# Two maxima of a query tile in neighbouring PSUM buffers, reduced by one DVE instruction

**Profiler page.** How to read it: one execution, slowest core, us unless ns; L and a number is a source line. 1 busy time by engine, 2 the same in 40 slices (tenths; PEclk the granted TensorE clock), 3 DMA queues, 4 the chain that set the end, 5 groups by cost and what they waited for, 6 DMA issues and landing times.

```text
span 4138.4 us, 58856 instructions
## 1 busy us (share of the span) xinstructions
PE 3896.9 (94%) x21408; PEld 1861.6 (45%) x21408; DVE 2868.3 (69%) x5862; ACT 2321.2 (56%) x4121; POOL 757.1 (18%) x832
## 2 busy tenths in 40 slices
PE   6898999999979999999999999999999999999997
PEld 3444444445434444444444444444444445544442
DVE  6687486676756767757777658776587675776773
ACT  2565455655546555665556655666456654566665
POOL 2212111122110231102211122111221013111100
PEclk8899999999989999999999999999999999999999
DMA  6343232343222422333332422324242342212210
GB/s 190 73 85 88 50 65 46 72 90 67 43 42 54 90 51 42 53 63 88 43 52 44 77 69 42 52 52 83 63 52 42 65 89 53 38 31 26 30 19 11
DMA packets 159185, 246.93 MB, mean 60 GB/s; under 512 B 32177, under 2 KB 83633, under 8 KB 157617
## 3 DMA queue, kind: packets, MB, share of 16 engines
q1 hardware_dynamic: 152272, 225.60, 29.4%
q0 software_dynamic: 6144, 16.79, 1.6%
q10 hardware_dynamic: 480, 0.79, 0.1%
HBM read 96.01 MB, written 44.83 MB: 34 GB/s over the span
## 4 chain that ended last, share of the span: by engine, by line
PE 78%; DVE 5%; DMA 4%; ACT 4%; issue 4%; SPq 3%; POOL 2%; POOLq 0%; DVEq 0%; ACTq 0%
PE pv L934 17%; PE bank L915 16%; PE bank L946 13%; PE bank L1069 5%; PE bank L1059 5%; PE bank L1006 5%; PE bank L1051 3%; PE bank L1043 2%; PE bank L995 2%; PE bank L1035 2%; DVE maxes L1263 2%; ACT prob L1126 2%; PE bank L968 2%; DMA out<-acc 1%; SPq L840 1%
## 5 line engine op out<-in xcount | busy, mean ns | idle before, releaser
L1126 ACT ACTIVATE prob<-bank 128x512 f32<-128x512 f32 (+1 forms) x3264 | 1801.3, 589 | 1312.6 <-PE bank L915 1298.7
L1263 DVE TENSOR_REDUCE maxes<-bank 128x1 f32<-128x512 f32 (+3 forms) x3264 | 2001.6, 672 | 462.3 <-PE bank L946 342.0
L915 PE MATMUL bank<-qstack,kstack 99*128 99x512 bf16 (+3 forms) x3584 | 1125.1, 364 | 81.0 <-DVE maxes L1263 37.8
L946 PE MATMUL bank<-kstack,qstack 96*128 96x512 bf16 (+3 forms) x3584 | 1010.0, 362 | 46.6 <-DVE maxes L1263 31.7
L934 PE MATMUL pv<-prob,values 128*17 128x512 f32 (+3 forms) x7168 | 872.9, 559 | 46.2 <-POOL prob L1673 29.5
L915 PEld LDWEIGHTS bank<-qstack,kstack 99*128 99x128 bf16 x3584 | 313.5, 98 | 867.4 <-ACT prob L1126 315.5
L946 PEld LDWEIGHTS bank<-kstack,qstack 96*128 96x128 bf16 x3584 | 337.5, 98 | 466.6 <-DVE maxes L1263 114.2
L1673 POOL TENSOR_SCALAR_AFFINE_SELECT prob<-prob 128x512 f32<-128x512 f32 x256 | 164.6, 653 | 805.8 <-ACT prob L1126 805.6
L934 PEld LDWEIGHTS pv<-prob,values 128*17 128x17 f32 x7168 | 119.6, 96 | 383.0 <-issue 187.2
L1059 PE MATMUL bank<-normT,wexp 128*128 128x256 f32 x1024 | 262.3, 380 | 3.8 <-ACT prob L1126 2.7
L1069 PE MATMUL bank<-wcon,hid 128*128 128x256 f32 x1024 | 255.2, 382 | 4.3 <-ACT hid L1198 3.1
(11 more groups left out here) (181 smaller groups left out, 3241.4 us busy)
## 6 DMA issues: line engine op xcount, KB each, us to landing
qstack<-part SPq DMA_DIRECT2D x384, 128.0 KB, 5.8
kstack<-part SPq DMA_DIRECT2D x378, 128.0 KB, 6.3
w_tile<-in_expert_w SPq DMA_DIRECT2D x120, 384.0 KB, 3.0
x_tile<-sorted_x SPq DMA_DIRECT2D x120, 128.0 KB, 3.1
sorted_y<-y_tile SPq DMA_DIRECT2D x120, 128.0 KB, 1.7
acc<-in_x SPq DMA_DIRECT2D x8, 1024.0 KB, 5.7
x_scratch<-acc SPq DMA_DIRECT2D x32, 256.0 KB, 2.1
acc<-x_scratch SPq DMA_DIRECT2D x8, 1024.0 KB, 4.8
```

Source lines behind the costliest of these rows:

```text
L915: m = pe.matmul(bank[:, k * (HALF - c0):(k + 1) * (HALF - c0)], c.kstack[slot][0:SROWS + MROWS, head, kt * P:(kt + 1) * P], c.qstack[slot] ...
L946: m = pe.matmul(bank[:, k * width:(k + 1) * width], c.qstack[slot][0:SROWS, head, t * P:(t + 1) * P], c.kstack[slot][0:SROWS, head, half * ...
L1126: act.activation(c.prob[step_ % 2][:, j + 1 - many:j + 1, c0:HALF], bank[:, 0:many * (HALF - c0)].rearrange("p (m w) -> p m w", m=many), A ...
L1263: dve.tensor_reduce(c.maxes[n % 2][:, half, j + 1 - many:j + 1, t], bank[:, 0:many * width].rearrange("p (m w) -> p m w", m=many), AX, ALU ...
```

**Starting point.**

- time, median of 3: 4136.56 us (4136.32 to 4137.43)
- the profiled execution's own time: 4140.15 us
- its span: 4138.4 us
- granted TensorE clock, mean: 0.973 of full speed
- TensorE matmul (PE) busy: 3896.9 us, 94%
- TensorE weight load (PEld) busy: 1861.6 us, 45%
- VectorE (DVE) busy: 2868.3 us, 69%
- ScalarE (ACT) busy: 2321.2 us, 56%
- GpSimd (POOL) busy: 757.1 us, 18%
- chain of work that ended last: PE 78%, DVE 5%, DMA 4%, ACT 4%
- PE busy in the stretch from 3700 to 4000 us, all second layer: 296.21 of 300 us, granted clock 1.00
- DVE busy in the same stretch: 218.47 of 300 us

**Computes.**

```python
x = L0_attn_encodings                                  # [8, 1024, 256]
xn = _layernorm(x)
x = x + _L0_attn_ref(xn, ...) + _L0_ffn_ref(xn, ...)
xn = _layernorm(x)
x = x + _L1_attn_ref(xn, ...) + _L1_ffn_ref(xn, ...)
return x

# inside _L0_attn_ref
scores = jnp.einsum('bhki,bhqi->bhkq', k, q) / math.sqrt(HS)
scores = jnp.where(mask, scores, jnp.float32(NEG_INF))
prob = jax.nn.softmax(scores, axis=2)                  # over the keys
# inside _L1_attn_ref
sc = jnp.einsum('bhqd,bhkd->bhqk', q * gh, k) / jnp.sqrt(jnp.asarray(dh, x.dtype))
at = jax.nn.softmax(sc, axis=-1)
```

**Patch.** A tile is `paired` when it has more than 512 keys: every query tile of the second layer (8 a head) and query tiles 6 and 7 of the first. (Tiles 4 and 5 of the first layer have over 512 keys too, and stay as they were.) For a paired tile the stage `max` stands once instead of twice. It takes two neighbouring banks, which must be banks 0 and 1, 2 and 3, or 4 and 5; both matmuls write there without a wait between them, and one `tensor_reduce` goes over 512 + width columns. Six banks are declared as three double tensors for it. The scheduler counts a pair as two of the four banks of the maxima, and begins it only when both banks of a place are free; a single stage still takes the bank that came free first. In the second layer `max_join` becomes a copy. All of the order is made anew by the same scheduler.

```diff
+def paired(n, t):
+    return layer(n) == 1 or t >= 6
+
+def banks_of(kind, args):
+    if kind == "max":
+        return 2 if paired(args[0], args[2]) else 1
+    return 1
...
 def first_stages(n):
-    tiles = [(max_width(n, t, half), t, half) for t in range(TT) for half in range(2) if max_width(n, t, half) > 0]
+    tiles = [(max_width(n, t, half), t, half) for t in range(TT) for half in range(2)
+             if max_width(n, t, half) > 0 and not (paired(n, t) and half == 0)]
...
-    return together(width) * width / HALF
+    return together(width) * width / HALF + banks_of(kind, args) - 1
...
             held = self.held[pool]
-            free = [self.free(held[-HOLD[pool]])] if len(held) >= HOLD[pool] else [0.0]
-            free.append(min(self.free(was) for was in self.user))
+            most = HOLD[pool] + 1 - banks_of(kind, args)
+            free = [self.free(held[-most])] if len(held) >= most else [0.0]
+            free.append(self.place(kind, args)[0])
...
+    def place(self, kind, args):
+        many = banks_of(kind, args)
+        return min((max(self.free(self.user[b + i]) for i in range(many)), b) for b in range(0, N_BANK + 1 - many, many))
...
-                b = min(range(N_BANK), key=lambda x: self.free(self.user[x]))
...
+                b = self.place(kind, args)[1]
+                many = banks_of(kind, args)
...
+                self.user[b:b + many] = [(kind, args)] * many
+                self.held["fill" if kind in FILLS else kind] += [(kind, args)] * many
...
-        self.bank = [bank(f"bank{i}") for i in range(N_BANK)]
+        self.twin = [ctx.enter_context(nc.psum_tensor(f"bank{i}", [P, 2 * HALF], F32)) for i in range(N_BANK // 2)]
+        self.bank = [self.twin[i // 2][:, i % 2 * HALF:(i % 2 + 1) * HALF] for i in range(N_BANK - 1)] + [bank(f"bank{N_BANK // 2}")]
...
+            if paired(n, t):
+                pe.matmul(bank[:], c.qstack[slot][0:SROWS, j, t * P:(t + 1) * P], c.kstack[slot][0:SROWS, j, 0:HALF],
+                          start=True, stop=True)
+                bank = c.bank[o.bank[kind, args] + 1]
...
+            if paired(n, t):
+                dve.tensor_reduce(c.maxes[n % 2][:, 0, j, t:t + 1], c.twin[o.bank[kind, args] // 2][:, 0:HALF + width], AX, ALU.max,
+                                  negate=True).then_inc(s["dve_max"], 1)
+                n_max += 1
+                continue
...
+            else:
+                dve.tensor_copy(c.negmax[:].rearrange("p (h t) -> p h t", h=QH),
+                                c.maxes[n % 2][:, 0, :, :]).then_inc(s["dve_join"], 1)
```

More of the change, by code:

```diff
@@ L477, in put @@
             if i == 0 and kind != "product":
-                b = min(range(N_BANK), key=lambda x: self.free(self.user[x]))
-                self.bank[kind, args], self.bank_before[kind, args] = b, self.user[b]
-                self.user[b] = (kind, args)
-                self.held["fill" if kind in FILLS else kind].append((kind, args))
+                b = self.place(kind, args)[1]
+                many = banks_of(kind, args)
+                self.bank[kind, args] = b
+                self.bank_before[kind, args] = [x for x in dict.fromkeys(self.user[b:b + many]) if x is not None]
+                self.user[b:b + many] = [(kind, args)] * many
+                self.held["fill" if kind in FILLS else kind] += [(kind, args)] * many
         if i < pieces - 1:
@@ L679, in freed @@
     def freed(self, kind, args):
[L681 to L687, removed]
+        out = {}
+        for was in self.bank_before[kind, args]:
+            if was[0] == "qk" and layer(was[1][0]) == 0:
+                was = ("qk_rest", was[1])
+            for sem in {"score": ("act_exp",), "max": ("dve_max",)}.get(was[0], ("act_fill", "dve_fill")):
+                if (sem, *was) in self.value:
+                    out[sem] = max(out.get(sem, 0), self.value[(sem, *was)])
+        return tuple(out.items())
 SEMS = ["weights_first", "weights_fly", "weights_rest", "x_in0", "x_in1", "stored0", "stored1", "cleared", "scattered", "tile_in", "tile_out", "gathered",
@@ L940, in tensor_program @@
             slot, width = n % SLOTS, max_width(n, t, half)
-            if (t, half) == (0, 0) and j == ends(width)[0]:
+            if t == 0 and j == ends(width)[0]:
                 pe.wait_ge(s[f"stack_in{slot}"], 192 * (n // SLOTS + 1))
@@ L1268, in vector_program @@
             n, = args
-            dve.memset(c.maxes[n % 2][:, 1, :, 0:4], BIG).then_inc(s["dve_init"], 1)
+            dve.memset(c.maxes[n % 2][:, 1, :, 0:4], BIG)
+            dve.memset(c.maxes[n % 2][:, 1, :, 6:8], BIG).then_inc(s["dve_init"], 1)
         elif kind == "max_join":
@@ L1274, in vector_program @@
                 dve.wait_ge(s["dve_init"], o.after("dve_init", "max_init", n))
-            dve.tensor_tensor(c.negmax[:].rearrange("p (h t) -> p h t", h=QH), c.maxes[n % 2][:, 0, :, :],
-                              c.maxes[n % 2][:, 1, :, :], ALU.min).then_inc(s["dve_join"], 1)
+                dve.tensor_tensor(c.negmax[:].rearrange("p (h t) -> p h t", h=QH), c.maxes[n % 2][:, 0, :, :],
+                                  c.maxes[n % 2][:, 1, :, :], ALU.min).then_inc(s["dve_join"], 1)
+            else:
+                dve.tensor_copy(c.negmax[:].rearrange("p (h t) -> p h t", h=QH),
+                                c.maxes[n % 2][:, 0, :, :]).then_inc(s["dve_join"], 1)
         elif kind == "max_turn":
```

**Estimate beforehand.** The prediction took TensorE to bound the kernel where the change acts. A loss of 32 us in the second layer's periods, less 8 us from VectorE's smaller backlog, gave 4160 us, with a range of 4100 to 4235.

**Outcome.** Run time stayed within half a per cent, up by 0.31%.

The changed kernel takes 4150.07 us (median of 6 runs, 4146.15 to 4160.4), the kernel before 4136.62 us beside it. The ratio is 1.0031, 95% interval [1.0017, 1.0046]: slower by 0.3%, or 13 us. The profiled execution is the fastest of the six, and the one before (4140.15 us) was 3.5 us above its median, so the spans show only 6 of the 13 us (4144.4 us against 4138.4).

What follows compares the result with a forecast made beforehand.

Steps and rivals of the forecast that it cites:

- TensorE bounds the kernel and its matmuls stay the same: Second layer: TensorE busy 296 of 300 us at full clock, VectorE 218; the change only shortens VectorE's work.
- 1024 columns take 1214 ns, 0.15 us less than two reductions, so VectorE loses 190 us: VectorE's reductions for maxima, both layers: 0.15 us saved on each of 1280 pairs, about 190 us in all.
- Little of that is on the path, some 8 us: TensorE's 70 us of waits for maxima: the smaller VectorE backlog gives back 11%, some 8 us.
- Aligned places leave often only one pair in flight; a pair then costs 1.85 us: PSUM banks: scattered holding often leaves one pair in flight, costing 1.85 us against 1.24 us for two singles.
- The stream of maxima falls behind in the second layer, 1 us for each of its 32 periods: Second layer, near each period's end only maxima are left: 1 us lost in each of 32 periods, 32 us.
- The strongest way to the other side: Two pairs nearly always in flight, half of TensorE's 70 us of waits gone: about 4102 us; faster by over 0.2%: 0.35.

**Why the prediction was right in its direction, partly by luck, and only in part in its reasons.**

The change made the kernel 0.3% slower (4150.07 against 4136.62 us, 13 us; the prediction had 4160, a loss of 24). **The loss comes with the new stages and the order that the scheduler makes for them, not with the wide instruction, and its sign is that of the order that came out.** With the new order kept and each pair reduced by two instructions as before, the kernel took 4158.96 us, ratio 1.0046: the loss is all there without the wide instruction. Nor is the 0.3% a fixed price of the new stages. With one scheduling constant moved from 0.35 to 0.36 us in both kernels, the kernel before took 4156.65 us and the changed one 4119.13; with 0.34 they took 4120.78 and 4172.73. Changed against before is thus +0.3%, -0.9% and +1.3% in three pairs of orders. The means of the ratios are 1.0000 and 1.0024, a difference that three such pairs can't tell from nothing. That the kernel became slower, as forecast, was luck to this extent: at 0.36 the same change made it faster.

What happened in the measured pair can be read from TensorE's waits. Its idle time rose from 241.4 to 250.0 us. In that sum one wait of 21.7 us is missing, and some 30 us of others have come: 15.7 more for GpSimd's causal masks (29.5 to 45.2), 8.8 more for the join of the maxima, the rest in small pieces. In the long wait the DMA of a period's maxima stood behind an expert tile's loads and the stack's twelve DMAs in SyncE's list. With that one entry moved ahead, the kernel before took 4122.71 us, ratio 0.9962. Such waits are not peculiar to one order: all three orders without pairs have them (22.3, 50.6 and 27.6 us), and all orders with pairs nearly lack them (8.2 us at most). Why pairs do away with them was not isolated.

Point by point:

- *TensorE bounds the kernel and its matmuls stay the same.* Right: busy 3896.9 us before, 3894.4 after.
- *1024 columns take 1214 ns, 0.15 us less than two reductions, so VectorE loses 190 us.* The instruction's time was right (1218 ns), the sum was not: VectorE's busy time fell by 66 us, and by 73.5 us where hardly more than the instruction differs, 0.06 us for each of the 1280 pairs. The term was mis-sized because neighbouring reductions overlap: ten singles took 6.19 us, 0.62 each and not 0.68, a spacing that the prediction itself used further on, and three pairs in a row took 3.48 us, 1.16 each and not 1.22.
- *Little of that is on the path, some 8 us.* Not contradicted: with the wide and with the narrow reductions in the same order the ratios differ by 0.15%, or 6 us, but their intervals overlap.
- *Aligned places leave often only one pair in flight; a pair then costs 1.85 us.* The state occurs, the reason given for it failed. Of the second layer's 1024 pairs, 651 had their first matmul begun before the previous pair's reduction had ended, so two were in flight; the other 373 came alone. Letting pairs begin at any bank left this as it was (649), and brought 0.7% in time with one lag and cost 0.3% with the other.
- *The stream of maxima falls behind in the second layer, 1 us for each of its 32 periods.* The place and the sign were right, the size was too large, and the sum left out what else the order changes. In the second layer's periods TensorE's waits for maxima rose from 10.6 to 24.1 us, and all its idle time other than for the maxima's DMA from 41.4 to 61.4, 20 us or 0.6 us a period (7.5 and 20 us with the other two lags). The total of the layer hides it, 63.1 us before and 61.8 after, since the wait of 21.7 us had stood there. The first layer's periods and the start, which the prediction left out, gave another 10 us. (The second layer's periods average 68.5 us in the trace, not 65, so the stream had a little more room than the prediction gave it.)
- *The strongest way to the other side: nothing lost at the banks and half of the waits for maxima gone, 4102 us.* These waits did not shrink in sum, 77.8 us before and after. A faster time did come with another order (4119.13 us), but there they were 81.6 us; that order has less idle time elsewhere and less time at the half clock.

The prediction didn't ask what a new order does by itself. The list of waits of the kernel before held the sign of it: a single wait of 21.7 us for a DMA, 0.5% of the span, which hangs on one place in one list.

Still open is why orders with pairs have more idle time apart from the maxima's DMA, 238 to 260 us against 201 to 219 with the three lags. The waits for the masks are 16 to 22 us of it at equal lag, those for maxima in the second layer 10 to 15. That two halves take and free their banks together, and that coarser stages leave the scheduler less to put between two products, are both possible; neither was isolated, since the wide reduction in the old order did not run.

**What to carry to other kernels.**

Where a program's scheduler places every stage, a change of one stage's length changes the order of all, and the time moves by what a new order is worth: here the kernel without pairs took from 0.4% less to 0.4% more than its own first order with no instruction changed, and the kernel with pairs from 0.5% less to 0.9% more. Measure that scatter first, by a small move of one scheduling constant in both kernels, and take a change's effect from several pairs of orders, or from a kernel that keeps the new order and undoes the instruction. Look at long single waits in the list of waits, above all for a DMA that stands late in the list of the engine that issues it: taking one of 21.7 us away brought 0.4%, while 66 us less of work for an engine with slack brought nothing that is clear of the noise. And read waits by stage: a total that stays at 77.8 us can hide one layer's waits more than doubled.

**What the runs showed of the hardware that was not expected.**

- TensorE's granted clock is at its lower level (1.2 of 2.4 GHz) mostly around and after its longer waits, and orders differ in this as much as in idle time. In the kernel before, the granted clock fell to 0.50 during the wait of 21.7 us, at 1215.7 us, and rose again at 1239.6, when TensorE was back at work since 1234.6. With the lag of 0.36 us the kernel before has 188.0 us of busy time at the lower level and the changed one 132.2; half of the difference, 28 us, is some 70% of the 40 us between their spans. With half of this time taken off, TensorE's work is the same within 11 us in eleven kernels. The Trainium skill, page "TensorE: Matmul & The Clock Gate", section "Terms", puts the penalty at about the throttled time times one less the granted share. The traces agree if only the part in which TensorE is busy is counted (154.5 of 222.7 us in the kernel before): with all of it taken, the work of the eleven kernels differs by 24 us.
- Reductions from PSUM that follow each other overlap: 0.62 us apart at 0.68 us each for 512 columns, 1.16 apart at 1.22 each for 1024. A saving of fixed cost taken from the mean duration of one instruction was therefore too high: 0.15 us for a pair, where VectorE's busy time fell by 0.06 (73.5 us over 1280 pairs).
- One VectorE instruction can reduce over two neighbouring PSUM banks, at the rate of one bank: 1024 columns took 1218 ns, where the step from 384 to 512 columns (549 to 682 ns), carried on, makes 1214.
